# A selective scan whose input term comes half from turns and half from products with a diagonal

### Which function is being tuned?

```python
delta = jax.nn.softplus(dt @ W_dt.T + b_dt)
A = -jnp.exp(A_log)
...
def step(h, inp):
    d_t, u_t, B_t, C_t = inp
    dA = jnp.exp(d_t[..., None] * A)                   # channels x states
    dBu = (d_t * u_t)[..., None] * B_t[:, None, :]     # channels x states
    h = dA * h + dBu
    y = jnp.einsum('bdn,bn->bd', h, C_t)
    return (h, y)
```

### What does the change do?

For each step, tiles 0 and 1 of the four token tiles of a chunk are handled as before. For tiles 2 and 3, ScalarE scales the 128x128 identity by B on the partitions, which gives a diagonal matrix (dg), and TensorE multiplies: delta*u, with tokens on the partitions, is the weight, and the diagonal streams through. The result lands in the same columns of dBu. Nothing else changes in the order of the work; the function that turned is renamed to b_products.

```diff
--- before.py
+++ after.py
@@ -753,7 +753,9 @@
                     HB = 2
                     NU = ND // HB
                     RN = 2
-                    dBT = [sb(ph, f"dBT{b}_{q}", [P, TPC, DI]) for q in range(2)]
+                    NC = 2
+                    dBT = [sb(ph, f"dBT{b}_{q}", [P, NC, DI]) for q in range(2)]
+                    dg = [sb(ph, f"dg{b}_{q}", [P, TPC - NC, P]) for q in range(2)]
                     dA = [sb(ph, f"dA{b}_{q}", [P, ND, BANK]) for q in range(2)]
                     hst = [sb(ph, f"hst{b}_{q}", [P, ND, BANK]) for q in range(2)]
                     hc = [sb(ph, f"hc{b}_{q}", [P, ND, BANK]) for q in range(2)]
@@ -784,8 +786,9 @@
                         pe.sem_inc(s_dBu, FREE_DBU)
                         pe.sem_inc(s_acc, FREE_ACC)
 
-                        def turn_products(k, q, first=False):
-
+                        def b_products(c, n, q, first=False):
+
+                            k = c * NS + n
                             pe.wait_ge(s_dbt, k + 1)
                             for f in range(NU):
                                 if not first:
@@ -793,8 +796,13 @@
                                 for j in range(HB):
                                     m = f * HB + j
                                     for i in range(TPC):
-                                        last = nc.tensor.transpose(dBu[f][:, j, i * P:(i + 1) * P],
-                                                                   dBT[q][:, i, m * P:(m + 1) * P], ident[:])
+                                        dst = dBu[f][:, j, i * P:(i + 1) * P]
+                                        cols = slice(m * P, (m + 1) * P)
+                                        if i < NC:
+                                            last = nc.tensor.transpose(dst, dBT[q][:, i, cols], ident[:])
+                                        else:
+                                            last = nc.tensor.matmul(dst, duT[:, c * TPC + i, cols], dg[q][:, i - NC, :],
+                                                                    start=True, stop=True)
                                 last.then_inc(s_dBu, 1)
 
                         def accumulate(k, q, first=False, final=False):
@@ -806,24 +814,24 @@
                                                             start=first and m == 0, stop=final and m == ND - 1)
                             last.then_inc(s_acc, 1)
 
-                        turn_products(0, 0, first=True)
+                        b_products(0, 0, 0, first=True)
                         for c in range(CH):
                             k = c * NS
-                            turn_products(k + 1, 1)
+                            b_products(c, 1, 1)
                             if c:
                                 accumulate(k - 1, 1, final=True)
-                            turn_products(k + 2, 0)
+                            b_products(c, 2, 0)
                             if c:
                                 pe.wait_ge(s_keep, c)
                             accumulate(k, 0, first=True)
                             with pe.Fori(2, NS - 3, 2) as n:
                                 for q in range(2):
-                                    turn_products(k + n + (q + 1), 1 - q)
+                                    b_products(c, n + (q + 1), 1 - q)
                                     accumulate(k + n + (q - 1), 1 - q)
-                            turn_products(k + NS - 1, 1)
+                            b_products(c, NS - 1, 1)
                             accumulate(k + NS - 3, 1)
                             if c + 1 < CH:
-                                turn_products(k + NS, 0)
+                                b_products(c + 1, 0, 0)
                             accumulate(k + NS - 2, 0)
                         accumulate(CH * NS - 1, 1, final=True)
 
@@ -836,8 +844,8 @@
                             k = c * NS + n
                             act.wait_ge(s_dBu, k * NU - 2 * NU + NU + FREE_DBU)
                             for i in range(TPC):
-                                last = nc.scalar.activation(dBT[q][:, i, :], duT[:, c * TPC + i, :], ACT.Copy,
-                                                            scale=bT[:, c * TPC + i, ds(n, 1)])
+                                dst, src = (dBT[q][:, i, :], duT[:, c * TPC + i, :]) if i < NC else (dg[q][:, i - NC, :], ident[:])
+                                last = nc.scalar.activation(dst, src, ACT.Copy, scale=bT[:, c * TPC + i, ds(n, 1)])
                             last.then_inc(s_dbt, 1)
 
                         def decay(c, n, q):
```

### What does the profiler show before the change?

How to read it: one execution, slowest core, us unless ns; L and a number is a source line. 1 busy time by engine, 2 the same in 40 slices (tenths; PEclk the granted TensorE clock), 3 DMA queues, 4 the chain that set the end, 5 groups by cost and what they waited for, 6 DMA issues and landing times. The chain is left out here.

```text
span 4501.0 us, 80460 instructions
## 1 busy us (share of the span) xinstructions
PE 3473.3 (77%) x21776; PEld 2733.7 (61%) x21776; DVE 3419.3 (76%) x3847; ACT 3045.5 (68%) x5623; POOL 2512.5 (56%) x746
## 2 busy tenths in 40 slices
PE   4677777777777756777777777777489988979999
PEld 2266676667676532666766766765355555446666
DVE  6699999999999566999999999995744444772222
ACT  3699999999999526999999999994110023121211
POOL 1189989899899421898998998994100000010000
PEclk7699999999999976999999999999689999969999
DMA  2012212122211201112222221222100000010000
GB/s 82 26 53 51 52 51 55 48 56 51 52 52 54 66 28 29 50 51 55 51 53 51 51 52 51 55 52 66 33 0 0 0 10 1 0 37 5 9 9 14
DMA packets 103826, 176.22 MB, mean 39 GB/s; under 512 B 9296, under 2 KB 31440, under 8 KB 102736
## 3 DMA queue, kind: packets, MB, share of 16 engines
q1 hardware_dynamic: 103760, 175.44, 14.9%
HBM read 161.78 MB, written 13.63 MB: 39 GB/s over the span
## 5 line engine op out<-in xcount | busy, mean ns | idle before, releaser
L928 DVE TENSOR_TENSOR_SCAN hst<-dA,hlast,dBu 128x512 f32<-128x512 f32 x2048 | 2445.0, 1260 | 138.0 <-issue 65.9
L908 POOL TENSOR_TENSOR hc<-hst,cbc 128x2048 f32<-128x2048 f32 x512 | 2334.9, 4560 | 265.0 <-DVE hst L928 233.6
L796 PE MATMUL dBu<-ident,dBT 128*128 128x128 f32 x8192 | 1116.9, 280 | 614.4 <-DVE hst L928 600.3
L796 PEld LDWEIGHTS dBu<-ident,dBT 128*128 128x128 f32 x8192 | 892.2, 142 | 778.5 <-DVE hst L928 744.5
L839 ACT ACTIVATE dBT<-duT,bT 128x512 f32<-128x512 f32 x2048 | 1321.7, 742 | 0.9 <-PEq L784 0.9
L848 ACT ACTIVATE dA<-xd,a_neg 128x512 f32<-128x512 f32 x2048 | 1321.6, 742 | 0.0
L804 PE MATMUL yT<-ident,hc 128*128 128x128 f32 x8192 | 988.5, 274 | 28.4 <-ACT duT L861 18.8
L804 PEld LDWEIGHTS yT<-ident,hc 128*128 128x128 f32 x8192 | 919.7, 142 | 30.7 <-ACT duT L861 20.2
L1481 DVE SCALAR_TENSOR_TENSOR hs<-psm,rw,hs 128x256 f32 x256 | 112.3, 480 | 322.9 <-PE psm L1443 322.8
L1113 PE MATMUL psq<-wq,q_nT 128*128 128x384 f32 x1024 | 337.6, 488 | 13.6 <-POOL q_nT L1095 13.6
L1464 ACT ACTIVATE inter<-psg 128x512 f32<-128x512 f32 x128 | 76.4, 597 | 329.4 <-PE psg L1432 329.4
(11 more groups left out here) (189 smaller groups left out, 2557.7 us busy)
## 6 DMA issues: line engine op xcount, KB each, us to landing
cbc<-c_dram SPq DMA_DIRECT2D x256, 512.0 KB, 4.9
u_dram<-u SPq DMA_DIRECT2D x8, 1024.0 KB, 3.9
ur<-u_dram SPq DMA_DIRECT2D x8, 1024.0 KB, 6.5
resid<-in_x SPq DMA_DIRECT2D x8, 512.0 KB, 8.5
w<-in_w SPq DMA_DIRECT2D x4, 1024.0 KB, 9.1
out<-resid SPq DMA_DIRECT2D x8, 512.0 KB, 2.9
wq<-in_qkv SPq DMA_DIRECT2D x6, 512.0 KB, 7.3
wmod<-in_wmod SPq DMA_DIRECT2D x1, 1536.0 KB, 6.5
```

Of the source, the lines that this page charges most:

```text
L796: last = nc.tensor.transpose(dBu[f][:, j, i * P:(i + 1) * P], dBT[q][:, i, m * P:(m + 1) * P], ident[:])
L908: nc.gpsimd.tensor_tensor(hc[w][:], hst[w][:], cbc[r][:, w, :].unsqueeze(1) .to_broadcast([P, ND, BANK]), ALU.mult).then_inc(s_hc, 1)
L928: nc.vector.tensor_tensor_scan(hst[q][:, m, :], dA[q][:, m, :], dBu[f][:, j, :], hlast[:, m, ds(n, 1)], ALU.mult, ALU.add).then_inc(s_scan, 1)
```

### How fast was the old version?

| what | value |
|---|---|
| time, median of 3 runs | 4500.19 us (4499.98 to 4501.59) |
| the profiled execution, its own time | 4502.77 us |
| its span in the profile | 4501.0 us |
| TensorE busy | 3473.3 us (77%) |
| VectorE busy | 3419.3 us (76%) |
| ScalarE busy | 3045.5 us (68%) |
| GpSimd busy | 2512.5 us (56%) |
| the 2,048 scans on VectorE | 2445.0 us, from 226.8 to 3085.1 us |
| the 2,048 scalings that make dBT on ScalarE | 1321.7 us |
| the 8,192 turns of dBT on TensorE | 1116.9 us |

### What happened to the run time?

Run time went down by 1.1%.

The changed kernel took 4452.13 us (median of 4 runs, 4451.57 to 4454.30), beside 4500.89 us for the kernel before in the same job. The ratio is 0.9892, with a 95% interval from 0.9880 to 0.9904: 48.8 us less. The forecast had the direction, but its likeliest time, 4486 us, was 34 us too high, and the time lies 2.9 us under the range.

A forecast was written before the change was run, and what follows sets the result against it. The prediction took ScalarE's 5.00 us round as the bound in 130 steps a sample, then the 4.94 us loop of VectorE and GpSimd; 130 x 0.06 is 8 us, 16 us for both samples, giving 4486 us, range 4455 to 4545.

The forecast's parts named there:

- The step that failed: In the scan, only steps where VectorE waited on something other than GpSimd's states gain: 130 x 0.06, 8 us a sample.
- the row with the 130 waits: Profile row of the first sample: VectorE waited on something other than GpSimd's states 130 times, 27.5 us.
- The loop as the new floor: In the scan, the loop of VectorE and GpSimd over two steps takes 9.88 us and stays at 4.94 us a step.
- ScalarE's relief: In the scan, two scalings of 128 columns at 0.23 us save 0.8 us a step; ScalarE's round falls to about 4.2.
- TensorE pays off the path: In the scan, eight products replacing eight turns add some 0.9 us; TensorE's round reaches 4.4 or 4.7 us, under 4.94.
- The rival: In the scan, products cost 0.30 us, TensorE bounds at about 5.1 us a step, time near 4550 us; slower had 0.30.

### Why the prediction had the direction right and the size wrong

**The main cause.** In the kernel before, ScalarE was the bound of every chunk of the scan. In a chunk it was busy for 322.15 of 322.15 us: 64 rounds of 5.00 us and one copy of the accumulated result out of PSUM, 2.0 us. The change takes ScalarE out of that place (288.04 of 315.88 us). The next bound is a loop: VectorE scans a step, GpSimd multiplies its states by C, and only then may VectorE write that buffer again, two steps later. It takes 9.87 us for two steps and sets 64 x 4.94 = 316 us. The chunk is 6.27 us shorter; the scans of the two samples went from 1287.02 to 1263.1 us each, 47.8 us together of the 48.8 us that were measured.

**The step that failed.** The prediction put ScalarE's round at 5.00 us before and the loop's step at 4.94 us after, and both were right. It then gave the gain only to the 130 steps of a sample in which VectorE waited for something other than GpSimd, 130 x 0.06 = 8 us, and 16 us in all. The other steps already went at the loop's 4.94 us, so they seemed to have nothing to gain. They ran so fast because VectorE had been held up at the change of chunks and was catching up on a ScalarE that had meanwhile worked on. At the first change VectorE's step took 8.73 us, 3.7 more than 5.00. In some 26 steps at the loop's pace it won back about 1.6 us (26 x 0.06); then it waited 0.2 us in every step again, at ScalarE's 5.00 us. The other 2 us were the copy, by which ScalarE itself was later. The hold-up came from ScalarE too: its queue reached the copy at 559.52 us, TensorE waited for it 3.12 us and VectorE 3.93 us.

The prediction left these waits and the 2.0 us of the copy out of its sum. For an engine that never idles, the sum is over all of its work: 512 steps of 5.00 - 9.87 / 2 = 0.065 us make 33 us, and six copies of 2.0 us another 12 (the fourth copy of a sample comes after its scan), 45 us against the measured 47.8 us of the scans. Some 3 us are not accounted for. A smaller slip lay in the count: the row with the 130 waits begins 133 us into the scan; the whole of both scans has 312 of them, which by the same rule makes 19 us.

That the wait at the chunk change was no loss of its own was shown by moving the copy one place earlier in the kernel before. In the first sample VectorE's waits at the changes shrank from 12.9 to 8.9 us, its small waits of 0.2 us a step grew from 27.1 to 41.1 us, ScalarE stayed busy for 322.15 of 322.15 us, and the time stayed at 4500.75 us (ratio 1.000, 0.9991 to 1.001).

**The loop as the new floor: right.** With one tile multiplied instead of two, ScalarE is busy for 307.31 of 315.88 us and the time is 4454.7 us, the same within 0.06%: once ScalarE is under the loop, more relief buys nothing. With GpSimd's multiplication cut to three of four channel groups (it leaves out the fourth), from 4.56 to 3.47 us, the changed kernel went on to 4412.2 us, so GpSimd's part of the loop did hold it. That was 40 us less where 70 had been expected; what holds the kernel there, at 4.87 us a step, is open. The profile of the changed kernel names ScalarE's exponential for VectorE's wait (24.2 us, 103 times), although ScalarE itself waits 99.6 us. GpSimd's multiplication that started at 897.75 ended at 902.32, and VectorE started 0.44 us later, at 902.76. In the kernel before, the first of the two multiplications from 904.12 on ended at 908.68 (4.56 us), and VectorE started 0.44 us later, at 909.12. The hand-over is the same, and only the name in the row differs.

**ScalarE's relief: oversized, without effect.** A scaling of 128 columns was put at 0.23 us, from a 4-column copy behind which the next instruction starts 0.10 us later; it takes 0.295 us. The Trainium skill, "ScalarE: Activation LUTs", section "What ACT_TABLE_LOAD costs", gives 280 ns + 0.833 ns a column for an activation with one pointer operand and an overlap of 93 ns between neighbours, which makes an estimate of 0.294 us for 128 columns; the trace agrees with its 0.295. The 4-column copy takes no scale from a pointer, which would make it a poor yardstick; no run tested that. ScalarE's busy time in a chunk fell by 34.1 us, 0.53 us a step, where 0.8 was forecast.

**TensorE pays off the path: right.** TensorE's busy time in a chunk rose from 243.87 to 296.04 us, 0.82 us a step, where 0.9 was forecast. With ScalarE relieved alone (two of four scalings cut to 128 of 512 channels, which leaves out the rest of the input term) and TensorE left with its turns the kernel took 4452.8 us, the same as the change: eight dearer products in a step cost the time nothing. The rival, in which a product costs 0.30 us and TensorE becomes the bound near 4550 us, did not come: 0.82 us over eight products is 0.10 us more than a turn of about 0.11, so 0.21 us.

### What carries over to other kernels?

When an engine shows no idle time over a stretch, the stretch is as long as the sum of its work, odd jobs included, and relief is worth that sum less the next loop's. Waits of other engines in the stretch are not to be added to it or taken from it: a late engine makes a large wait in one place, and its consumer's catching up hides that lateness in others. Before counting waits, take two equal marks of the busiest engine, a period apart, and compare its sum with the period of the next loop.

### What was not expected of the hardware?

An fp32 product of 128x128 by 128x128 appears as two instructions with two weight loads (8,192 for 4,096 products), and still costs only about twice a turn (0.21 against 0.11 us), mixed among turns; the granted clock of the chunk stayed at full rate, 0.99 before and 1.00 after, so TensorE ran at 2.4 GHz with turns alone as well as with products among them.
